# Attention written out per batch on VectorE, with the next batch's first tiles normalised before the present batch ends

### Which function is being tuned?

```python
# x: (4, 2048, 256); 16 heads of 16; 64 landmarks, each the mean of 32 tokens
h = layernorm(x)
q, k, v = split(h @ Wqkv + bqkv); q = q / 4
q_l, k_l = landmark_means(q), landmark_means(k)
a1, a2, a3 = softmax(q @ k_l.T), softmax(q_l @ k_l.T), softmax(q_l @ k.T)
out = a1 @ (pinv(a2, 6 steps) @ (a3 @ v))
x = x + out @ Wout + bout
x = x + fp4_ffn(layernorm(x)); x = x + ssm(layernorm(x)); x = x + moe(layernorm(x))
```

### Which lines change?

VectorE's loop over the batches becomes four copies of its program with constant indices. The first two groups of batches 1 to 3 are normalised in rounds 16 and 17 of the batch before, behind `update(12)` and `update(13)`. VectorE and ScalarE no longer wait for `batch` at the head of a batch (VectorE does once, ahead of the first). TensorE waits for it only ahead of `values(0)`, behind `turn(0)`, `turn(1)` and `queries_keys(0)`. GpSimd's wait stays. The loops of TensorE, ScalarE and GpSimd stay loops.

```diff
--- before.py
+++ after.py
@@ -335,7 +335,7 @@
             @block.vector
             def _(dve):
-                with dve.Fori(0, B) as b:
+                for b in range(B):
                     c = Chain(dve, s["dve"], b * CHAIN)
                     links = [0]
@@ -343,15 +343,12 @@
                         links[0] += 1
                         c.link(ins)
-                    dve.wait_ge(s["batch"], b + 1)
-
-
-                    def normalise(g):
+                    def normalise(g, b=b):
                         need(dve, s["tx"], b, 4, g - 1)
                         for j in range(4):
                             i = b * BATCH_TILES + 4 * g + j
-                            ins = dve.tensor_scalar(xn[:, g % 2, j, :], sh.x[:, i, :], sh.rstd[:, bass.ds(i, 1)],
-                                                    sh.shift[:, bass.ds(i, 1)], ALU.mult, ALU.add)
+                            ins = dve.tensor_scalar(xn[:, g % 2, j, :], sh.x[:, i, :], sh.rstd[:, i:i + 1],
+                                                    sh.shift[:, i:i + 1], ALU.mult, ALU.add)
                         ins.then_inc(s["xn"], 1)
                     def take_v(g):
@@ -370,8 +367,10 @@
                                                    t[:, :, g * 512:(g + 1) * 512].rearrange("p k (m l) -> p k m l", l=PER_MARK),
                                                    X_AXIS, ALU.add))
-                    normalise(0)
-                    normalise(1)
+                    if b == 0:
+                        dve.wait_ge(s["batch"], 1)
+                        normalise(0)
+                        normalise(1)
                     for g in range(4):
                         if g < 2:
                             normalise(g + 2)
@@ -517,14 +516,21 @@
                         if t == BATCH_TILES - 1:
                             ins.then_inc(s["batch"], 1)
-                    steps_of([(3, weigh), (0, centre), (4, update)])
+                    for step in range(BATCH_TILES + 4):
+                        if 3 <= step < BATCH_TILES + 3:
+                            weigh(step - 3)
+                        if step < BATCH_TILES:
+                            centre(step)
+                        if step >= 4:
+                            update(step - 4)
+                        if b + 1 < B and 0 <= step - BATCH_TILES < 2:
+                            normalise(step - BATCH_TILES, b + 1)
                     assert links[0] == CHAIN, links[0]
             @block.scalar
             def _(act):
                 act.preload_act_table_set("natural_log_exp_and_others")
                 with act.Fori(0, B) as b:
-                    act.wait_ge(s["batch"], b + 1)
                     def copy_xnT(g):
                         need(act, s["tx"], b, 4, g + 1)
@@ -631,7 +637,6 @@
             @block.tensor
             def _(pe):
                 with pe.Fori(0, B) as b:
-                    pe.wait_ge(s["batch"], b + 1)
                     def turn(g):
@@ -665,6 +670,8 @@
                         if g < 3:
                             turn(g + 1)
                         queries_keys(g)
+                        if g == 0:
+                            pe.wait_ge(s["batch"], b + 1)
                         if g < 2:
                             values(g)
                     values(2)
```

### What did one profiled run look like?

One profiled execution on the slowest core, in us unless ns is written; L12 is line 12 of the kernel. 1 busy time (PEld: TensorE's weight loads), 2 busy tenths in 40 slices (PEclk: granted clock), 3 DMA queues, 4 the chain that ended last, 5 costly groups with the idle time before them and its releaser, 6 DMA issues. The chain is left out here.

```text
span 3388.6 us, 53216 instructions
## 1 busy us (share of the span) xinstructions
PE 2766.8 (82%) x17900; PEld 1863.4 (55%) x17901; DVE 1693.8 (50%) x2840; ACT 1018.5 (30%) x2311; POOL 991.8 (29%) x1049
## 2 busy tenths in 40 slices
PE   4888978978972899999958677766099999999994
PEld 2665665655652566666634335745066666666662
DVE  4565465465467888888745453356322222222222
ACT  2343353453452222222213235632022222222220
POOL 1001001001002455545512232232475180001885
PEclk9899899899896999999968886568599999999997
DMA  3000000000002400000000000025132131111333
GB/s 116 2 2 2 2 2 1 2 2 1 2 2 88 174 1 0 0 0 0 1 15 31 25 37 7 0 71 180 65 128 101 56 104 51 45 45 58 104 111 101
DMA packets 89607, 147.02 MB, mean 43 GB/s; under 512 B 12824, under 2 KB 67736, under 8 KB 89240
## 3 DMA queue, kind: packets, MB, share of 16 engines
q1 hardware_dynamic: 75400, 104.63, 9.2%
q0 software_dynamic: 14016, 39.86, 3.6%
HBM read 71.05 MB, written 73.40 MB: 43 GB/s over the span
## 5 line engine op out<-in xcount | busy, mean ns | idle before, releaser
L2243 PE MATMUL moe_ps<-moe_w,moe_xT 128*128 x1216 | 549.4, 595 | 1.7 <-ACT moe_xT L2271 1.7
L2291 DVE TENSOR_TENSOR moe_y<-moe_sg,moe_ps 128x512 f32<-128x512 f32 x152 | 104.5, 688 | 704.7 <-PE moe_ps L2243 669.4
L2243 PEld LDWEIGHTS moe_ps<-moe_w,moe_xT 128*128 128x128 f32 x1216 | 231.9, 191 | 229.7 <-issue 222.1
L1177 PE MATMUL ffn_ps_gu<-ffn_w_gu_T,ffn_xqT 128*128 128x352 f32 x1024 | 324.3, 470 | 5.0 <-DVE ffn_h L1142 4.5
L2260 PE MATMUL moe_ps<-moe_w,moe_yT 128*128 x1216 | 287.5, 380 | 0.0
L2135 POOL DMA_INDIRECT moe_ya<-rows_out,moe_pos x128 | 124.9, 976 | 469.1 <-issue 341.8
L334 POOL TENSOR_TENSOR x<-x,att_bo 128x256 f32 x64 | 46.2, 757 | 734.0 <-DVE att_xn L353 734.0
L1177 PEld LDWEIGHTS ffn_ps_gu<-ffn_w_gu_T,ffn_xqT 128*128 128x128 f32 x1024 | 191.6, 192 | 122.8 <-issue 26.8
L1198 PE MATMUL ffn_ps_y<-ffn_w_d_T,ffn_hqT 128*128 128x256 f32 (+1 forms) x768 | 195.3, 396 | 51.2 <-ACT ffn_hqT L1066 50.0
L2260 PEld LDWEIGHTS moe_ps<-moe_w,moe_yT 128*128 128x128 f32 x1216 | 219.4, 190 | 23.5
L1085 POOL TENSOR_TENSOR ffn_ah<-ffn_ah,ffn_mh 128x704 f32<-128x704 f32 x64 | 108.5, 1695 | 296.3 <-DVE ffn_ah L895 296.3
(11 more groups left out here) (348 smaller groups left out, 5357.3 us busy)
## 6 DMA issues: line engine op xcount, KB each, us to landing
rows_in<-ffn_zeros SPq DMA_DIRECT2D x38, 512.0 KB, 5.9
moe_xi<-rows_in SPq DMA_DIRECT2D x152, 128.0 KB, 2.1
rows_out<-moe_yo SPq DMA_DIRECT2D x152, 128.0 KB
x<-in_hidden SPq DMA_DIRECT2D x8, 1024.0 KB, 12.0
gate_scratch<-ssm_gate SPq DMA_DIRECT2D x16, 512.0 KB, 2.6
ssm_gin<-gate_scratch SPq DMA_DIRECT2D x16, 512.0 KB, 4.0
moe_w<-in_w1T SPq DMA_DIRECT2D x2, 4096.0 KB, 19.4
out<-x POOLq DMA_DIRECT2D x12, 512.0 KB, 3.6
```

The source lines that it names most:

```text
L1177: ins = pe.matmul(ps_gu[:, n, 0:FF_HALF], xqT[:, slot, k * P:(k + 1) * P], w_gu_T[:, k, n * FF_HALF:(n + 1) * FF_HALF], start=(k == 0), st ...
L2243: ins = pe.matmul(ps[:, 1 + 2 * slot + half, :], xT4[:, slot, k * P:(k + 1) * P], w1[:, k, bass.ds(expert * (2 * INTER) + half * INTER, IN ...
L2291: dve.tensor_tensor(y[:, slot, :], sg[:, slot, :], ps[:, 2 + 2 * slot, :], ALU.mult).then_inc(s["y"], 1)
```

### What were the times without the change?

| what | value |
|---|---|
| median of 3 runs | 3391.05 us (3389.92 to 3392.19) |
| profiled execution, its own time | 3390.4 us |
| its span | 3388.6 us |
| TensorE matmul busy in the span | 2766.8 us (82%) |
| VectorE busy in the span | 1693.8 us (50%) |
| ScalarE busy in the span | 1018.5 us (30%) |
| normalising (`xn`, line 353), 64 tiles | 30.6 us |

### What happened to the run time?

Run time went down by 0.50%.

The changed kernel took 3371.17 us (median of 5 runs, 3366.44 to 3378.47) against 3389.94 us of the kernel before (5 runs, 3384.34 to 3392.19): a ratio of 0.9950, 95% interval 0.9933 to 0.9966, 18.8 us less.

A forecast was written before the change was run, and what follows sets the result against it. TensorE was taken to set the pace, standing still at each of three batch boundaries. Gains of 6, 13, 18 or 25 us, depending on TensorE's edge and the clock, made about 14 us likeliest: 3377 us, range 3364 to 3387.

The forecast's parts named there:

- likeliest 14: Over the three batch boundaries, the likeliest total gain was about 14 us, giving 3377 us.
- VectorE's loop edge is in TensorE's wait: At each batch boundary, VectorE's unaccounted 3.14 us at its loop's edge lies in TensorE's standstill; the change removes it.
- The normalising leaves the wait too: At each batch boundary, the change also takes the 1.4 us normalising of the first four tiles out of TensorE's wait.
- TensorE has an edge of its own, hidden so far, of about 3 us: At boundaries, if TensorE's loop edge costs about 3 us, the gain is 2.1 us each; if nothing, about 4.3.
- The added normalising delays the last output product by 1.2 us: In the last rounds, 3.5 us of added VectorE work partly delays two weighings; last output product 1.2 us later.
- The clock stays up: Behind each boundary, 7.88 us of slow TensorE work would halve, gaining about 4 us; somewhat more than an even chance.
- The sum: Three boundaries: 6 us with edge and lost clock, 13 without edge, 18 with edge and clock kept, 25 with both gains.
- a TensorE edge and a lost clock: At boundaries, turning begins near 286.6 instead of 288.73 us, gaining 2.1 us each, 6 us over three.
- Nothing behind the attention changes, so the gain reaches the end: In the stages after the attention, nothing changes, so the attention's gain should reach the kernel's end.
- The way to a slower end: Inside the rounds, VectorE's four times longer code stalls on fetching, 3.14 us per batch: about 3398 us; slower given 0.05.

### Why was the prediction right, and which steps of it were not?

The forecast was 3377 us, 3364 to 3387; the measured 3371.17 us lies in it. The main cause of the measured outcome has two halves. In the attention, TensorE no longer waits at a batch boundary for the edge of VectorE's loop (3.14 us of idle time where the loop goes back to its head) and the normalising behind it: with VectorE's program written out and nothing else changed, the kernel took 3370.49 us, the whole of the change's time. That is 9.2 us of the 19.8 between the two traces. The other 10.6 us come from the stages behind, unchanged in code, in which TensorE ran less long at the low clock: when the same attention was followed by a delay of 8.0 us, those 10.6 us went as well and the kernel took 3390.59 us. The first half was forecast, at a likeliest 14 us; its 9.2 us alone would have given about 3381 us, still inside the range. The second was luck.

- **VectorE's loop edge is in TensorE's wait.** Right. Without the loop, 0.03 us lie between the last statistics and the normalising instead of 3.14. The Trainium skill says, in "Runtime: NRT & Kernel Launch", section "Instruction fetch mechanics", that a taken branch whose target is not in the pages that the engine holds forces a fetch before execution can go on. The traces agree as far as they go: the time goes with the loop, and not with the semaphore that stands at the same place. The jump, a fetch behind it and the loop's work with registers were not told apart.
- **The normalising leaves the wait too.** True, but it was worth little beyond the first part. With the early normalising alone, VectorE's loop kept, the standstill was 2.62 to 2.71 us; with the writing out alone, 3.04 to 4.22 us; with both, 2.56 to 2.65 us. The three batches behind a boundary took 736.9 us together with both parts and 738.1 with the writing out alone, 0.4 us more each. That the attention nevertheless ended within 0.03 us of the whole change is because its first batch ended 1.2 us earlier; whether the added normalising or the clock made that difference, one trace of each does not show.
- **TensorE has an edge of its own, hidden so far, of about 3 us.** Right: 2.56 to 2.65 us at three boundaries, put down to "issue". Written out as well, TensorE's program shows no standstill, and the kernel took 3350.07 us.
- **The added normalising delays the last output product by 1.2 us.** Mis-sized: it was 0.16 us (from the last row maximum of `centre` to that product, 10.99 us before, 11.15 after). VectorE was waiting for ScalarE's reciprocals in those rounds, and the normalising, 1.37 and 1.36 us instead of the 3.5 assumed for both groups, fitted into the waits; `weigh` followed 0.17 us late, not once for each group.
- **The clock stays up, with somewhat more than an even chance, for 4 us a boundary.** This failed. It fell again, only later: the first turning ran at the full clock (1.09 us instead of 1.97), and then 6.8 us followed at 0.50. That is 0.9 us a boundary. Only with no standstill at all, TensorE written out, did it stay at 1.00 behind the boundaries.
- **The sum.** For a TensorE edge and a lost clock the prediction had 2.1 us a boundary, 6 in all. That term does not come out of its own figures: with the output product 1.2 us later (283.12 and 1.2) and an edge of 3 us, the turning would begin at about 287.3 us and not 286.6, a gain of 1.4 us. The boundaries gave 2.8 us of standstill and 0.9 us of clock, less 0.16 us, some 3.5 us each; the three batches behind them took 10.9 us less in all. The first batch ended 1.75 us later. There the clock fell once more than before: 16 products of the values took 5.01 us instead of 3.72. What was left is 9.2 us, against the likeliest 14.
- **Nothing behind the attention changes, so the gain reaches the end.** This step failed, in the kernel's favour: the code is the same, but its time is not. That the total came near the forecast is luck: 10.6 us nobody had counted made up for the clock that was not kept. The Trainium skill says in "TensorE: Matmul & The Clock Gate", section "Part 1: The HAM clock gate", that TensorE is throttled by default, activity releases it, and the number of slow matmuls varies between runs of one kernel. The runs agree as far as totals go: those of one kernel spread over 5 to 14 us; but the shift of 19.4 us between the change and its delayed copy was larger and held over 12 runs of the latter, none of which overlaps with a run of the change.
- **The way to a slower end**, stalls on fetching the longer program of VectorE inside the rounds, did not come: the attention ended 9.2 us earlier, and ahead of VectorE's normalising no idle time put down to "issue" is left at the boundaries.

What stays open is how the start of a stage decides its clock. Starts of 999.9, 1022.0, 1024.2, 1032.2 and 1033.4 us gave 2349.3, 2355.4, 2344.6, 2358.1 and 2355.2 us for the same work, one execution each, with TensorE's busy time following; no rule is read from these points. The start is not all of it, as runs of one kernel differ by several us. Nor was it tried whether the kernel before, delayed by a few us, also has a faster place.

### What carries over to other kernels?

Where several engines loop over the same large body and meet at its head, each pays its own edge (the idle time where its loop goes back to its head), about 3 us here, and they hide one another: look for the idle time that is put down to "issue" behind the last instruction of the body on every engine, and take away the edge of the engine that bounds the kernel, not just that of the one that shows as the releaser. Moving work ahead of a barrier brings little that shortening the same wait has brought already: 0.4 us a batch here. And before a few tenths of a per cent are credited to a change, compare TensorE's busy time in the stages that the change does not touch: a shift of their start was worth 10.6 us here, more than the 9.2 us of the change itself. One trace of each kernel does not show this apart from chance; 12 runs with a delay put in did.

### What did the runs show of the hardware that was not expected?

The edge of one and the same loop is not of one length. TensorE's took 2.56 to 2.65 us in the changed kernel, 4.22 us at one boundary with VectorE written out alone, and 3.01, 3.07 and 4.15 us in the kernel with the delay behind its attention, whose program is the same up to there.

The gap ahead of the next batch's work counted twice. With 2.6 us of it the granted clock fell to 0.50 for 6.8 us behind it; with TensorE's program written out as well there was no gap, the clock stayed at 1.00 for all of the 11.1 us read, and the stretch from the last output product to the first sum of the values took 13.5 us instead of 19.1, 5.6 us less for a gap of 2.6.

The main loop of the state-space layer, 640 matmuls of the same code, took 283.8 to 293.2 us in six traces, with a mean granted clock of 0.87 to 0.83.
